# A gated recurrence in blocks of 32 tokens: dot products copied over DRAM, far reads without the last fold, a sixteen-token fold in two parts, and an unread product in the middle blocks

## The chip, the cores and the metric

One Trainium2 chip, one program on its 8 cores (NeuronCores), each with its own 2 of the 16 samples. A core has five engines that run their own queues of instructions and meet through semaphores: TensorE (matrix products, PE), VectorE (DVE), ScalarE (ACT), GpSimd (POOL) and SyncE (SP), which here only issues DMAs. The metric is the device time in microseconds of the slowest core.

## The reference

A decoder of two layers; every core runs all of it for its samples. The change touches only the first stage, the attention of layer 0, which is a recurrence over 128 tokens with a state of 128 x 128 for each of 16 heads:

```python
def step(S, xs):
    q_t, k_t, v_t, a_t, b_t = xs
    Sk = jnp.einsum('bhvk,bhk->bhv', S, k_t)
    S = a_t[..., None] * S - (b_t[..., None] * (Sk - v_t))[..., None] * k_t[:, :, None, :]
    o_t = jnp.einsum('bhvk,bhk->bhv', S, q_t)
    return (S, o_t)
```

`q`, `k` and `v` come from projections, a causal convolution over 4 tokens and a silu, `a` from a sigmoid (a decay for each row of the state and each token), `beta` from a sigmoid. The output is normalized, gated and projected. Behind it come cross-attention, a feed-forward with 4-bit weights, and in layer 1 attention, cross-attention and a mixture of experts.

## The kernel before

The state is never built. As `k` is a vector of 128 per head, what token t gets from an earlier token s is the dot product of their keys (or of query and key), times the decays between them, times the vector `u` of s. So the kernel computes all dot products first and then solves for `u` token by token. Its layout puts the 128 rows of the state on the partitions and the 32 lanes (2 samples x 16 heads) along the free axis.

The 128 tokens fall into `NB` = 4 blocks of `BL` = 32, a block into `STEPS` = 8 steps of `N` = 4 tokens, and 16 tokens (`CH`) are a chunk (m = 0 to 7, two for each block). Each step n of block k runs like this:

- VectorE, `base(k, n)`: what the last group gave (`p_urgent`, lifted by decays) is subtracted from `wanted`. Line 610 is `read_far`, 627 base 0, 632 the lifting, 638 the subtraction, which waits for a named fold of GpSimd.
- VectorE, `solve(k, n)`: six short instructions and one more (lines 648, 650, 665) that writes the aged `u` into `aged4` or `octet` and raises `fresh`.
- TensorE, `turn` and `near_matmuls`: the aged `u` is transposed (lines 1298, 1290), ScalarE copies it back (1173, 1175), and TensorE makes `p_urgent` (1316, 1322), which the next base waits for, and then the deferred products (1326, 1336; the sixteen-token ones at step 3 in 1331 and 1332).
- VectorE, `read_deferred`: deferred products times decays into `prod4`, `prod8`, `prod16` (678 to 692), GpSimd folds them into `wanted` (910, 932).

`wanted[:, 0]` is the side of the keys, `wanted[:, 1]` that of the queries. At step 4 the fold is called 16k for the keys and 16q for the queries.

What lies farther back than the block comes in through `past`, where GpSimd and ScalarE write the block's aged `u`. TensorE turns it (`far`, 1377), multiplies it with the dot products in `near_far` (1386), VectorE reads the result (`read_far`) ahead of base 0 of the next block, and GpSimd folds it (`fold_far`). For the middle blocks (k = 1, 2, called `old`) the still older blocks are aged by ScalarE, turned (1350) and multiplied (1363) during the steps. `occupy` (line 152) is a 512-column product whose result nobody reads.

GpSimd also makes the tables of decays (`tables`, `half_tables`, `late_tables`, `span`, lines 793 to 854), scales the pair products (`weights` 864 and 866, `query_weights` 875) and sums the queries' outputs (`query_sum`, 884 and 889). Its order is written out by hand in its loop over k.

SyncE's queue has an order written out by hand too. `gather(k)` collects the pair products of block k in DRAM with 14 DMAs, `load_pairs(m)` brings those of chunk m to all partitions (`a_rows_k`, `a_rows_q`), and `load_near_far(slot, j, k)` brings the dot products of block j with the tokens after it from the tile `dots` into `near_far`, with 8 DMAs, since `dots` has a block's 32 tokens on 32 partitions and `near_far` wants four groups of lanes on 4 x 32. Six such loads are made: three ahead of block 1, three later.

Of the kernel before, what the change touches and what calls it, by code (L numbers as in the profile page):

```python
# [215 lines left out]
def layer0_attention(nc, g, early):  # L216
# [17 lines left out]
    with ExitStack() as st:  # L234
# [6 lines left out]
        dots = s.sb("dots", [P, 2, H, 2, FAR])  # L241
# [6 lines left out]
        wo = dots.rearrange("p b h c t -> p (b h c t)")[:, 0:H * D].rearrange("p (h d) -> p h d", h=H)  # L248
# [58 lines left out]
        near_rows = nc.dram_tensor("near_rows", [T * ROW + 4 * ROW], F32, kind="Internal").ap()  # L307
        beta_dram = nc.dram_tensor("beta_rows", [H, N2], F32, kind="Internal").ap()
# [37 lines left out]
        near_far_loaded = [counts(f"near_far_loaded{i}", by=16) for i in range(NB - 1)]  # L346
        halved, copied_half = counts("halved"), counts("copied_half")
# [27 lines left out]
        for k in range(NB):  # L375
            mine = [(1, "8_1a"), (2, "8_1b"), (3, "8_2"), (3, "4_2"), (4, "4_3")] if k else []
            following = [(4, "4_0"), (5, "8_0a"), (5, "4_1"), (7, "8_0b")] if k + 1 < NB else []
            for n in range(STEPS):
                SPACES += [(k, name) for at, name in mine if at == n] + [(k + 1, name) for at, name in following if at == n]

        def spaced_by(k, n):

            if k == 0:
                return SPACES.index((0, "4" if n % 2 == 0 else f"8_{n // 2}")) + 1
            return SPACES.index((k, {0: "4_0", 1: "8_0b", 2: "4_1", 3: "8_1b", 4: "4_2", 5: "8_2", 6: "4_3"}[n])) + 1

        TURN_OLD, MULTIPLY_OLD = {2: (0,), 3: (1,), 4: (2, 3)}, {5: range(4), 6: range(4, 8)}

        READS = {1: ["4@1"], 2: ["8k@2", "8q@2"], 3: ["4@3"], 4: ["16k0", "16k1", "16q0", "16q1"], 5: ["4@5"], 6: ["8k@6", "8q@6"], 7: ["4@7"]}
        FOLDS = {1: ["4@1"], 2: ["8k@2", "8q@2"], 3: ["4@3"], 4: ["16k", "16q"], 5: ["4@5"], 6: ["8k@6", "8q@6"], 7: ["4@7"]}  # L390
# [39 lines left out]
        with nc.Block() as block:  # L430

            @block.sync
            def _(sp):
# [82 lines left out]
            def _(dve):  # L516
# [83 lines left out]
                def read_far(k, c):  # L600

                    if c == 0:
# [3 lines left out]
                        folded.wait(dve, folded_by(k - 1, "4@7"))  # L606
# [6 lines left out]
                def base(k, n):  # L613
# [20 lines left out]
                    name = {1: "far_k1" if k else None, 2: "far_k23" if k else None, 3: "8k@2", 4: "far_k47" if k else None, 5: "16k", 6: "16k", 7: "8k@6"}[n]  # L634
# [31 lines left out]

                def read_deferred(k, n):
# [11 lines left out]
                    elif n == 4:  # L679
                        if k > 0:  # L680
                            folded.wait(dve, folded_by(k - 1, "16q"))
# [3 lines left out]
                        for b in range(2):  # L685
                            prodded.rise(dve.tensor_tensor(prod16[b], p_defer16[b][:, 1], after[:, 1:CH + 1, lanes_of(b)], ALU.mult))
                    else:
                        last = (k, "16k") if n == 6 else (k - 1, "8q@6")
# [17 lines left out]
                for k in range(NB):  # L706
                    if k > 0:
                        read_far(k, 0)
                    for n in range(STEPS):
# [5 lines left out]
                        read_deferred(k, n)  # L715
                        if k == 0 and n < len(OCTETS):
# [1854 lines left out]
```

How the kernel before makes its waits and increments, by code:

```python
    def wait(self):  # L57
        self.eng.wait_ge(self.sem, self.k)
# [8 lines left out]
    def wait(self, eng, k):  # L67
        if k > 0:
            eng.wait_ge(self.sem, k * self.by)
# [53 lines left out]
    def statistics(self, dve):  # L123
        for b in range(B):
            dve.bn_stats(self.stats[:, b, :], self.g.x[:, b, :]).then_inc(self.seen, 1)
        for b in range(B):
            dve.wait_ge(self.seen, b + 1)
            dve.bn_aggr(self.mean_var[:, b, :], self.stats[:, b, :]).then_inc(self.aggregated, 1)
        dve.wait_ge(self.aggregated, B)
        dve.tensor_scalar(self.var_eps[:, :], self.mean_var[:, :, 1], EPS, None, ALU.add).then_inc(self.eps_added, 1)
# [1 line left out]
    def inverse_root(self, pool):  # L132
        pool.wait_ge(self.eps_added, 1)
        pool.tensor_tensor(self.rstd[:, :], self.var_eps[:, :], self.g.minus_half[:, :], ALU.pow).then_inc(self.rooted, 1)
# [1 line left out]
    def apply(self, dve, out, normed):  # L136
        dve.wait_ge(self.rooted, 1)
        for b in range(B):
            dve.tensor_scalar(out[:, b, :], self.g.x[:, b, :], self.mean_var[:, b, 0:1], self.rstd[:, b:b + 1],
                              ALU.subtract, ALU.mult).then_inc(normed, 1)
# [291 lines left out]
            @block.sync  # L432
# [72 lines left out]
                    load_pairs(m)  # L505
                early.load_cross0(sp)
                past_used.wait(sp, 4 * (NB - 1))
                wo_loaded.rise(sp.dma_start(wo, g.dram["a0_wo"]))
                sp.wait_ge(early.cross0_loaded, early.cross0_all)
                for p in range(2):
                    sp.wait_ge(w_loaded[p].sem, 16 * (H // 2))
```

## Time and profile before

| | |
|---|---|
| three timed runs | 755.28, 760.72, 798.51 us; median 760.72 |
| profiled execution | 756.99 us, span 754.8 us on the slowest core (4); the other cores 747.8 to 754.5 |
| busy share of the span | PE 80%, PE weight loads 56%, VectorE 55%, ScalarE 34%, GpSimd 35% |
| mean granted TensorE clock | 0.88 of full speed |
| DMA | 31728 packets, 48.75 MB, 65 GB/s over the span |
| the stretch that is edited | the recurrence, from 146 to 357 us, and the DMAs ahead of it |

The shares are means over stages that have different limits; what counts is which wait ends last in the stretch that is edited. A row of a timeline merges like instructions that follow each other (x8: eight of them), and its time runs from the first to the end of the last. The clock is given in parts of full speed: 1.00 is 2.4 GHz, 0.50 is 1.2 GHz.

### The profile page before, as it was taken

Reading aid. Unit: us, or ns where it says so; the run is one execution under the profiler, and the core shown is the slowest. Engines: PE = TensorE matmul, PEld = TensorE weight load, DVE = VectorE, ACT = ScalarE, POOL = GpSimd, SP = SyncE. Lnnn points to the kernel's source line nnn. Section 1 sums busy time; section 2 is a strip of 40 time slices with the busy share of each in tenths; the row PEclk is TensorE's granted clock in tenths of the full one; section 3 lists DMA queues with packets and bytes.
Section 4 is the critical chain, followed back from the end, with each engine's and each line's share of the span. In section 5 each row is a group of like instructions: output and inputs, shape, how many; then the busy total and the mean of one; then the engine's idle time right before and its main releaser. Section 6 shows DMA issues by size and latency. Waiting matters only on the chain. (4 is left out here: it accounts for less than half of the span.)

```text
span 754.8 us, 10711 instructions; the slowest of 8 cores (747.8 to 754.8 us)
## 1 busy us (share of the span) xinstructions
PE 600.9 (80%) x3520; PEld 425.2 (56%) x3520; DVE 413.5 (55%) x1235; ACT 259.9 (34%) x847; POOL 267.6 (35%) x336
## 2 busy tenths in 40 slices
PE   0999996877036757785559999899899699899997
PEld 0777775544025537553217666568656445577775
DVE  1488887476076586477494598721255556432222
ACT  1466665413024244211251377521134156121110
POOL 0144445667158868776455019100100300000000
PEclk9999998898656656658789999989999799999999
DMA  4364550141112022016001960088000000000000
GB/s 116 107 157 155 161 157 16 57 106 16 36 56 70 1 71 70 2 56 206 1 0 21 132 177 1 1 294 293 15 12 1 0 1 1 0 1 1 0 1 14
DMA packets 31728, 48.75 MB, mean 65 GB/s; under 512 B 19717, under 2 KB 25367, under 8 KB 30616
## 3 DMA queue, kind: packets, MB, share of 16 engines
q1 hardware_dynamic: 29338, 45.97, 22.0%
q10 hardware_dynamic: 2336, 2.11, 1.2%
q8 instruction: 28, 0.46, 0.3%
q14 instruction: 26, 0.21, 0.1%
HBM read 45.17 MB, written 1.39 MB: 62 GB/s over the span
## 5 line engine op out<-in xcount | busy, mean ns | idle before, releaser
L152 PE MATMUL bank<-g_ones 128*128 128x512 f32 x142 | 84.8, 722 | 7.5 <-PEq L98 7.1
L1264 PE MATMUL bank<-a_xnT,a_wbuf 128*128 128x256 f32 x320 | 74.2, 389 | 0.0
L531 DVE SCALAR_TENSOR_TENSOR a_acc<-bank,a_scalars,a_acc 128x254 f32<-128x254 f32 (+2 forms) x144 | 59.9, 468 | 17.4 <-ACT a_acc L1035 17.4
L1264 PEld LDWEIGHTS bank<-a_xnT,a_wbuf 128*128 128x128 f32 x320 | 61.2, 195 | 9.3 <-issue 0.8
L1150 ACT COPY a_kept_u<-bank 128x128 f32<-128x128 f32 x32 | 8.5, 265 | 117.0 <-DVE a_aged L665 76.3
L152 PEld LDWEIGHTS bank<-g_ones 128*128 128x128 f32 x142 | 29.0, 228 | 32.0 <-issue 28.6
L2285 DVE TENSOR_TENSOR e_hidden<-e_gated,bank 128x256 f32<-128x256 f32 x28 | 11.8, 422 | 61.6 <-PE bank L2347 61.5
L776 POOL TENSOR_TENSOR a_q<-a_acc,a_sig 128x256 f32<-128x256 f32 x16 | 15.5, 966 | 75.5 <-ACT a_sig L1076 75.5
L1298 PE MATMUL bank<-g_ident,a_aged 128*128 128x128 f32 x16 | 6.4, 402 | 40.9 <-DVE a_aged L665 40.9
L1035 ACT ACTIVATE a_acc<-bank,a_scalars 128x256 f32<-128x256 f32 x48 | 23.7, 561 | 39.9 <-POOL a_kb L782 35.4
L1723 ACT ACTIVATE w_moe_up<-w_moe_up,c_low 128x256 f32<-128x256 f32 x64 | 32.0, 500 | 12.7 <-DVE c_low L1612 12.7
L2301 ACT ACTIVATE e_gated<-bank 128x256 f32<-128x256 f32 x28 | 10.8, 384 | 71.0 <-PE bank L2339 68.8
L610 DVE TENSOR_TENSOR g_moe_down<-bank,a_from_block 128x256 f32<-128x256 f32 x24 | 13.0, 613 | 38.3 <-POOL g_moe_down L910 38.3
L910 POOL TENSOR_TENSOR g_moe_down<-g_moe_down,a_prod 128x128 f32<-128x128 f32 (+2 forms) x36 | 24.2, 671 | 26.4 <-DVE a_prod L691 16.3
L2353 PE MATMUL bank<-g_moe_down,e_hidden 128*128 128x256 f32 x112 | 31.4, 404 | 0.5 <-DVE e_hidden L2285 0.5
L1298 PEld LDWEIGHTS bank<-g_ident,a_aged 128*128 128x128 f32 x16 | 2.7, 169 | 49.5 <-DVE a_aged L665 48.7
L2029 ACT ACTIVATE c_probs<-c_probs,c_low 128x128 f32<-128x128 f32 x64 | 24.8, 389 | 14.1 <-DVE c_low L1948 14.0
L2339 PE MATMUL bank<-e_xnT,w_moe_gate 128*128 128x256 f32 x112 | 28.8, 380 | 0.0
L2339 PE MATMUL bank<-e_xnT,w_moe_up 128*128 128x256 f32 x112 | 28.8, 379 | 0.0
L754 DVE RECIPROCAL g_moe_down<-g_moe_down 128x512 f32<-128x512 f32 x8 | 26.5, 3329 | 1.5 <-ACT g_moe_down L1234 1.5
L2280 DVE TENSOR_TENSOR m_hidden<-m_gated,bank 128x256 f32<-128x256 f32 x16 | 6.7, 421 | 37.2 <-ACT m_gated L2301 37.2
L1290 PE MATMUL bank<-g_ident,a_octet 128*128 128x128 f32 x32 | 9.1, 378 | 21.7 <-DVE a_octet L665 21.7
(342 smaller groups left out, 1546.4 us busy)
## 6 DMA issues: line engine op xcount, KB each, us to landing
a_wbuf<-in_a_w SPq DMA_DIRECT2D x16, 640.0 KB, 4.2
a_rows_q<-pairs_q SPq DMA_DIRECT2D x8, 640.0 KB, 4.2
w_moe_gate<-in_e_wg SPq DMA_DIRECT2D x1, 3584.0 KB, 14.4
w_moe_up<-in_e_wu SPq DMA_DIRECT2D x1, 3584.0 KB, 25.2
g_moe_down<-in_e_wd SPq DMA_DIRECT2D x1, 3584.0 KB, 35.8
a_codes<-in_m_codes SPq DMA_DIRECT2D x16, 192.0 KB, 3.5
w_moe_gate<-in_m_scales SPq DMA_DIRECT2D x24, 128.0 KB, 10.2
a_rows_k<-pairs_k SPq DMA_DIRECT2D x7, 384.0 KB, 4.0
```

Of the source, the lines that this page charges most:

```text
L152: pe.matmul(bank[:, :], g.ones[:, :], bcast(g.ones[:, :], 1, BANK // P), start=True, stop=True)
L531: ins = dve.scalar_tensor_tensor(o, raw_of(h, c)[:, :, 0:T - lag], scalar(h, 4 * c + j), o, ALU.mult, ALU.add)
L610: prodded.rise(dve.tensor_tensor(prod_far[:, c, :, lanes], p_far[j][:, :, c].rearrange("p l x -> p x l"), from_block[:, c:c + BL, lanes], ...
L754: inverted.rise(dve.reciprocal(root[i % 2], root[i % 2]))
L776: pool.tensor_tensor(q_h[p][:, :, :], acc[p][:, 0], sig[p][:, 0], ALU.mult)
L910: folded.rise(pool.tensor_tensor(to, to, by, ALU.subtract))
L1035: return act.activation(acc[p][:, c], raw_of(h, c), ACT.Identity, bias=scalar(h, 12 + c), scale=scalar(h, 4 * c + 3))
L1264: ins = pe.matmul(o, w[:, c, i * P:(i + 1) * P], xnT[:, c, :], start=(c == 0), stop=(c == KT - 1))
L1723: ins = act.activation(probs[:, step % 3, h], probs[:, step % 3, h], ACT.Exp, bias=low[:, step % 3, h:h + 1], scale=-1.0, accum_out=sums[: ...
L2029: ins = act.activation(probs[:, step % 3, i], probs[:, step % 3, i], ACT.Exp, bias=low[:, step % 3, i:i + 1], scale=-1.0, accum_out=sums[: ...
L2339: ins = pe.matmul(p_gu[t % 3][:, o:o + N_TOK], w[:, c, t * P:(t + 1) * P], xnT[:, c, :], start=(c == 0), stop=(c == KT - 1))
L2353: ins = pe.matmul(p_acc[b][:, 0:D], hidden[:, t % 3, b * T:(b + 1) * T], wd[:, t, :], start=(t == 0), stop=(t == tiles - 1))
```

## The change

Four edits, in the diff below.

- **Dots over DRAM.** `dots` is laid out by groups of lanes, four DMAs (`store_dots`) copy it to a DRAM tensor, and `load_near_far` is one DMA from there. SyncE waits for the four stores (`dots_stored`) behind gather 1 and ahead of the three early loads, which now all stand ahead of gathers 2 and 3.
- **Far reads.** `read_far(k, 0)` waits for `q_started` of the block before and for its far fold, no more for its fold 4@7.
- **Sixteen-token fold.** Fold 16k is two folds of VectorE's product (16ka, 16kb) and base 5 waits for the first alone. The 256-column part of the product (for the queries) moves on TensorE from step 3 to the end of step 4 (`late_matmuls`), its read from step 4 to step 5 (`read_late`), its fold behind 4@5 (`fold_late`). ScalarE's second `start_query` and the last two copies of old blocks go to step 5, the products of all eight old groups to step 6. GpSimd's writes to `past` and `query_weights(2k)` change their places, VectorE's `query` goes from steps 0 and 1 to 1 and 3, and two of its `space8` go to the end of the block before.
- **Unread product.** In the middle blocks `occupy` runs in steps 0 to 5, where it ran in step 0 alone.

```diff
-        dots = s.sb("dots", [P, 2, H, 2, FAR])
+        dots = s.sb("dots", [P, 4, 8, 2, FAR])
...
+        dots_dram = nc.dram_tensor("dots_rows", [NB - 1, 4, BL, 16, FAR], F32, kind="Internal").ap()
...
+                def store_dots():
+
+                    for i in range(4):
+                        dots_stored.rise(sp.dma_start(dots_dram[:, i].rearrange("j t g x -> j t (g x)"), dots[0:FAR, i].rearrange("p g c t -> p (g c t)")))
+
                 def load_near_far(slot, j, k):
 
-                    for i in range(4):
-                        for c in range(2):
-                            source = dots[j * BL:(j + 1) * BL, :, i::4, c, k * BL:(k + 1) * BL].rearrange("p b q x -> p (b q) x")
-                            near_far_loaded[slot].rise(sp.dma_start(near_far[i * BL:(i + 1) * BL, slot, :, c], source))
+                    source = dots_dram[j].rearrange("i t g x -> (i t) g x")[:, :, k * BL:(k + 1) * BL]
+                    near_far_loaded[slot].rise(sp.dma_start(near_far[:, slot].rearrange("p g c x -> p (g c) x"), source))
...
                 gather(0)
                 load_pairs(0)
                 load_pairs(1)
+                store_dots()
+                gather(1)
+                dots_stored.wait(sp, 4)
                 load_near_far(0, 0, 0)
-                gather(1)
                 load_near_far(1, 0, 1)
+                load_near_far(2, 1, 2)
                 for k in range(2, NB):
                     gather(k)
-                load_near_far(2, 1, 2)
...
                         spanned.wait(dve, k)
-                        folded.wait(dve, folded_by(k - 1, "4@7"))
+                        q_started.wait(dve, 2 * (k - 1))
+                        if k > 1:
+                            folded.wait(dve, folded_by(k - 1, "far_k47"))
...
+                def read_late(k):
+
+                    late_made.wait(dve, k + 1)
+                    if k > 0:
+                        folded.wait(dve, folded_by(k - 1, "16q"))
+                    for b in range(2):
+                        prodded.rise(dve.tensor_tensor(prod16[b], p_defer16[b][:, 1], from_half[:, 1:CH + 1, lanes_of(b)], ALU.mult))
...
+                        if n == 5:
+                            read_late(k)
...
-                        if k > 0 and n in (0, 1):
-                            query(2 * k - 1, (2 * n, 2 * n + 1))
-                        if k > 0 and n in (1, 2):
-                            space8(k, 1, slice(n - 1, n))
+                        if k > 0 and n in (1, 3):
+                            query(2 * k - 1, (n - 1, n))
+                        if k > 0 and n == 2:
+                            space8(k, 1, slice(1, 2))
...
                     if n == 4:
-                        q_started.wait(pool, 2 * k)
-                        fold(k, "16k", wanted[:, 0, x + N:x + CH], prod8[:, :], "16k1")
-                        prodded.wait(pool, read_by(k, "16q1"))
-                        for b in range(2):
-                            to = wanted[:, 1, x:x + CH, lanes_of(b)]
-                            ins = pool.tensor_tensor(to, to, prod16[b], ALU.subtract)
-                        folded.rise(ins)
+                        fold(k, "16ka", wanted[:, 0, x + N:x + 2 * N], prod8[:, 0:N], "16k1")
+                        fold(k, "16kb", wanted[:, 0, x + 2 * N:x + CH], prod8[:, N:], "16k1")
...
+                def fold_late(k):
+
+                    q_started.wait(pool, 2 * k)
+                    prodded.wait(pool, read_by(k, "16q1"))
+                    folded.wait(pool, folded_by(k, "16q") - 1)
+                    for b in range(2):
+                        to = wanted[:, 1, CH:, lanes_of(b)]
+                        ins = pool.tensor_tensor(to, to, prod16[b], ALU.subtract)
+                    folded.rise(ins)
...
-                    query_weights(2 * k)
                     fold_near(k, 4)
                     ripen(k, 4)
+                    query_weights(2 * k)
                     if far:
                         ripened.wait(pool, 4 * k + 3)
                         tables(2 * k + 2)
-                        fresh.wait(pool, STEPS * k + 4)
+                    fold_near(k, 5)
+                    fold_late(k)
+                    fold_keys(k, 6)
+                    if far:
+                        fresh.wait(pool, STEPS * k + 7)
                         for e in range(2):
                             write_past(k, octet[:, e], from_half[:, CH], 8 * e)
-                    fold_near(k, 5)
-                    fold_keys(k, 6)
-                    if far:
-                        fresh.wait(pool, STEPS * k + 6)
                         ripened.wait(pool, 4 * k + 4)
...
-        TURN_OLD, MULTIPLY_OLD = {2: (0,), 3: (1,), 4: (2, 3)}, {5: range(4), 6: range(4, 8)}
+        TURN_OLD, MULTIPLY_OLD = {2: (0,), 3: (1,), 4: (2, 3)}, {6: range(8)}
...
+                def late_matmuls():
+
+                    for b in range(2):
+                        ins = defer16(b, 1, 0)
+                    late_made.rise(ins)
...
                         near_matmuls(k, n)
+                        if n == 4:
+                            prodded.wait(pe, read_by(k, "16k1"))
+                            late_matmuls()
...
-                        else:
+                        if not old or n in (0,1,2,3,4,5):
                             occupy(pe, g, p_turn, 1)
```

## Rows read from the trace of the kernel before

**Rows 1.** Waits, the run: engine, tile, line, waited for; total us, times, longest.
```profile
DVE g_moe_down L610 <- POOL g_moe_down L910: 38.3, 3, 25.8
...
POOL a_rows_k L864 <- DMA a_rows_k<-pairs_k: 20.4, 2, 19.2
```

**Rows 2.** Timeline of SyncE's queue, 155 to 202: start us, us, line, operation, count.
```profile
155.04 6.09 SPq L474 DMA_DIRECT2D a_near_far<-a_dots  x8
...
170.99 5.26 SPq L474 DMA_DIRECT2D a_near_far<-a_dots  x8
176.30 3.98 SPq L459 DMA_DIRECT2D pairs_k<-near_rows  x6
...
195.70 5.25 SPq L474 DMA_DIRECT2D a_near_far<-a_dots  x8
201.06 0.53 SPq L482 DMA_DIRECT2D a_rows_k<-pairs_k  x1
```

**Rows 3.** Timeline of GpSimd, 184 to 207; in brackets: idle before and its releaser.
```profile
184.46 1.26 POOL L854 TENSOR_TENSOR a_from_block<-a_from_block,a_from_half 128x512 f32<-128x512 f32 x1 [0.23 <-POOL a_from_half L811]
204.94 0.85 POOL L864 TENSOR_TENSOR a_rows_k<-a_rows_k,a_decay 128x256 f32<-128x256 f32 x1 [19.22 <-DMA a_rows_k<-pairs_k]
205.74 0.45 POOL L866 TENSOR_TENSOR a_rows_k<-a_rows_k,a_ends 128x128 f32<-128x128 f32 x1
```

**Rows 4.** Timeline of VectorE: the hole, block 1's step 4, the next hole.
```profile
209.75 2.16 DVE L610 TENSOR_TENSOR g_moe_down<-bank,a_from_block 128x256 f32<-128x256 f32 x4 [25.84 <-POOL g_moe_down L910]
212.04 0.30 DVE L627 TENSOR_TENSOR bank<-g_moe_down 128x128 f32<-128x128 f32 x1
...
216.36 1.16 DVE L702 TENSOR_TENSOR a_rows_q<-a_rows_q,a_kept_u 128x512 f32<-128x512 f32 x2
...
237.93 0.62 DVE L684 TENSOR_TENSOR a_prod<-bank,a_from_half 128x192 f32<-128x192 f32 x2 [2.40 <-PE bank L1332]
...
240.77 0.29 DVE L638 TENSOR_TENSOR bank<-g_moe_down,bank 128x128 f32<-128x128 f32 x1 [0.68 <-POOL g_moe_down L910]
...
262.43 2.16 DVE L610 TENSOR_TENSOR g_moe_down<-bank,a_from_block 128x256 f32<-128x256 f32 x4 [6.58 <-POOL g_moe_down L910]
```

**Rows 5.** DMAs: packets, MB, share in 137:141.3, in 540:562; 544:548; `a_scalars`.
```profile
q1 hardware_dynamic: 144, 1.05, 59.4%
...
q1 hardware_dynamic: 36, 0.49, 5.7%
...
544.00:548.00 4.00, 3.33 (x17) 2.75 (x16) 0.00 (x0) 0.59 (x1) 0.00 (x0) 1.00 0.12 50
...
a_scalars<-in_a_w SPq DMA_DIRECT2D x1, 128.0 KB, 4.5
```

**Rows 6.** Timeline of TensorE, blocks 1 to 3: sixteen-token, far, old, unread products.
```profile
233.84 1.06 PE L1331 MATMUL bank<-a_spaced,a_uT 128*128 128x256 f32 x2
...
256.48 2.42 PE L1386 MATMUL bank<-a_near_far,a_pastT 32*128 32x64 f32 x64
...
304.68 3.69 PE L1363 MATMUL bank<-a_near_far,g_moe_down 32*128 32x64 f32 x64
308.31 2.08 PE L152 MATMUL bank<-g_ones 128*128 128x512 f32 x2
...
338.12 0.59 PE L1331 MATMUL bank<-a_spaced,a_uT 128*128 128x256 f32 x2
```

**Rows 7.** Timeline of GpSimd in block 1, 235 to 258.
```profile
235.26 1.18 POOL L875 TENSOR_TENSOR a_rows_q<-a_rows_q,a_decay 128x384 f32<-128x384 f32 x1
...
239.47 1.27 POOL L910 TENSOR_TENSOR g_moe_down<-g_moe_down,a_prod 128x384 f32<-128x384 f32 x1 [1.92 <-ACT g_moe_down L1166]
...
256.39 1.26 POOL L854 TENSOR_TENSOR a_from_block<-a_from_block,a_from_half 128x512 f32<-128x512 f32 x1 [0.22 <-issue]
```

**Rows 8.** Windows: PE, PEld, DVE, ACT, POOL busy; PEclk, DMA share, GB/s.
```profile
245.00:250.00 5.00, 4.55 (x43) 3.95 (x43) 3.42 (x12) 0.84 (x3) 4.69 (x9) 0.50 0.00 0
...
340.00:345.00 5.00, 3.17 (x13) 1.50 (x11) 3.41 (x11) 1.06 (x3) 5.00 (x7) 1.00 0.54 157
```

More of the change, by code:

```diff
@@ L346, in layer0_attention @@
         near_far_loaded = [counts(f"near_far_loaded{i}", by=16) for i in range(NB - 1)]
+        dots_stored, late_made = counts("dots_stored", by=16), counts("late_made")
         halved, copied_half = counts("halved"), counts("copied_half")
@@ L375, in layer0_attention @@
         for k in range(NB):
-            mine = [(1, "8_1a"), (2, "8_1b"), (3, "8_2"), (3, "4_2"), (4, "4_3")] if k else []
-            following = [(4, "4_0"), (5, "8_0a"), (5, "4_1"), (7, "8_0b")] if k + 1 < NB else []
+            mine = [(2, "8_1b"), (3, "8_2"), (3, "4_2"), (4, "4_3")] if k else []
+            following = [(4, "4_0"), (5, "4_1"), (7, "8_0"), (7, "8_1a")] if k + 1 < NB else []
             for n in range(STEPS):
@@ L632, in base @@
                     lifted.rise(dve.tensor_tensor(p_u, p_urgent, start_of(k, n)[:, 0:N], ALU.mult))
[L634 removed]
+                    name = {1: "far_k1" if k else None, 2: "far_k23" if k else None, 3: "8k@2", 4: "far_k47" if k else None, 5: "16ka", 6: "16kb", 7: "8k@6"}[n]
                     if name:
@@ L684, in read_deferred @@
                             prodded.rise(dve.tensor_tensor(prod8[:, :, lanes_of(b)], p_defer16[b][:, 0, N:CH], after[:, N:CH, lanes_of(b)], ALU.mult))
-                        for b in range(2):
-                            prodded.rise(dve.tensor_tensor(prod16[b], p_defer16[b][:, 1], after[:, 1:CH + 1, lanes_of(b)], ALU.mult))
                     else:
-                        last = (k, "16k") if n == 6 else (k - 1, "8q@6")
+                        last = (k, "16kb") if n == 6 else (k - 1, "8q@6")
                         if last[0] >= 0:
@@ L938, in fold_near @@
                         fold_queries(k, n)
+                def fold_late(k):
+                    q_started.wait(pool, 2 * k)
+                    prodded.wait(pool, read_by(k, "16q1"))
[4 more added lines that the diff above has]
+                    folded.rise(ins)
                 def fold_keys(k, n):
@@ L1194, in _ @@
                             first_turned_out.rise(act.copy(uT16[:, :, :], p_past[0][:, 0:2 * P].rearrange("p (b v) -> p b v", b=2)))
-                        if k > 0 and n in (1, 4):
-                            start_query(k, n // 3)
+                        if k > 0 and n in (1, 5):
+                            start_query(k, n // 5)
                         if k > 0 and n == 2:
@@ L1200, in _ @@
                             age_past(k, n)
-                        if old and n in (3, 4):
-                            for i in (2 * n - 6, 2 * n - 5):
+                        if old and n in (3, 5):
+                            for i in (n - 3, n - 2):
                                 copy_old(k, i)
@@ L1302, in turn, with defer16 @@
                     turned.rise(ins)
+                def defer16(b, c, lo):
+                    o = p_defer16[b][:, c, lo:]
+                    pe.matmul(o, uT16[:, b], spaced8[0][:, b, c, 8 + lo:], start=True, stop=False)
+                    return pe.matmul(o, uT8[:, b], spaced8[1][:, b, c, lo:], start=False, stop=True)
+                def late_matmuls():
+                    for b in range(2):
+                        ins = defer16(b, 1, 0)
+                    late_made.rise(ins)
                 def near_matmuls(k, n):
@@ L1328, in near_matmuls @@
                         for b in range(2):
-                            for c, lo in ((0, N), (1, 0)):
-                                o = p_defer16[b][:, c, lo:]
-                                pe.matmul(o, uT16[:, b], spaced8[0][:, b, c, 8 + lo:], start=True, stop=False)
-                                ins = pe.matmul(o, uT8[:, b], spaced8[1][:, b, c, lo:], start=False, stop=True)
+                            ins = defer16(b, 0, N)
                     else:
@@ L1355, in multiply_old @@
                     past_out.wait(pe, 4 * k)
-                    near_far_loaded[1].wait(pe, 8 * k)
+                    near_far_loaded[1].wait(pe, k)
                     if k > 1:
-                        near_far_loaded[2].wait(pe, 8)
+                        near_far_loaded[2].wait(pe, 1)
                     for j in range(k):
@@ L1379, in far @@
                             block_turned.rise(ins)
-                    near_far_loaded[0].wait(pe, 8 * (k + 1))
+                    near_far_loaded[0].wait(pe, k + 1)
                     first_turned_out.wait(pe, k + 1)
```

19 lines of the change are left out of this document (8 added, 11 removed).

## The prediction

> **What bounds the kernel now.** I looked first for the stretch that the edited functions fill. It is the recurrence of layer 0, from about 146 to 357 us of the 754.8 us span. Its four blocks of 32 tokens run one after the other and the next stage starts behind the last, so what a block gives back the kernel gets. Then I read who waits for whom. Two rows stand out [rows 1]: GpSimd waits 19.2 us at once for key pairs (`a_rows_k`), and VectorE waits three times for GpSimd's last fold, 38.3 us in all and 25.8 us at once. The two long waits are one hole, between block 0 and block 1.
>
> The SyncE queue says why [rows 2]. From 155.04 us it issues small DMAs without a pause: 8 of `load_near_far(0, 0, 0)`, 14 of gather 1 (until 170.99), 8 again, 28 of gathers 2 and 3 (176.30 to 195.70, 19.4 us), 8 more, and at 201.06 the pairs that GpSimd wants, which land at 204.94 [rows 3]. The queue is bound by issues, not by bytes. GpSimd had been ready at 184.46 + 1.26 = 185.7 us. After the landing come `weights` (until 206.2), the query fold, the query weights and fold 4@7, and only then may `read_far` start, at 209.75 [rows 3, 4].
>
> Each middle block has a smaller hole at its end: 6.58 us ahead of 262.43, and by the total of rows 1 another 38.3 - 25.8 - 6.6 = 5.9 us one block later. In step 4 VectorE stands 2.40 us for the sixteen-token product and then 0.68 us for fold 16k [rows 4]. TensorE's granted clock is often the lower of its two levels there, 1.2 GHz: 0.50 in 245 to 250 us, against 1.00 in the same steps of block 3 [rows 8].
>
> **Dots over DRAM.** It removes 24 issues, 6.09 + 5.26 + 5.25 = 16.6 us of SyncE ahead of the pairs [rows 2]. It adds 4 stores, 3 loads and a wait. A plain issue takes 0.5 us (0.53 in the 201.06 row), so the 7 cost 3.5 us. A load is now 2048 pieces of 128 bytes in one DMA. The nearest row is `a_scalars`, 2048 pieces of 64 bytes from DRAM, down in 4.5 us [rows 5]; I take 0.5 us of issue and 4.5 to land. Were issue to grow with the pieces, a load would cost what its eight did, 5.3 us: the upper bound.
>
> The wait, `dots_stored`, is the disputed term. Behind it on SyncE are the three loads, gathers 2 and 3 and the pairs of chunk 2. The stores carry 4 x 96 rows of 6144 B = 2.36 MB, and how long that takes depends on how many of the 16 DMA engines take part. The 128-row store of `near_rows` has 144 packets, one extra for each of 16 engines. The 34-row load of `experts_ones` has 36, two extra, with a DMA share of 0.12 = 2/16 and 50 GB/s [rows 5]. So the outermost slices are dealt out in equal numbers (34 = 2 x 17), at 25 GB/s for each engine. In the new store the two sides differ: 96 partitions in SBUF, but 3 blocks in DRAM, since the view of one `i` of `dots_dram` leaves a gap between blocks (`j t (g x)`). The rows bound it by 3 engines (75 GB/s, 31 us) and 16 (400 GB/s, 6 us). I take 3, the only count above 1 that deals out the DRAM side equally.
>
> The Trainium skill ("DMA: Bandwidth & Descriptors", section "Why a DMA increments its semaphore by 16 and not by 1") states it as a rule: a DMA uses the largest number of engines up to 16 that divides the slowest dimension of both sides. By it this store gets 3 engines and the sum below stands; a split by the source's 96 rows alone would give the first rival. The two packet counts agree with it; no row here has sides that differ.
>
> With 3 engines: the pair rows issued just before (two of 655 KB and one of 393 KB by their shapes, 4 us at 400 GB/s) hold the engines until about 158, the stores end at 158 + 31 = 189. Gather 1, issued by 155.0 + 2 + 9.9 = 166.9, covers only the first part. Then 1.5 us for three loads and 19.4 us for two gathers: pairs issued at 209.9, down 3.9 us later at 213.8, `weights` to 215.1, and block 1 solves, since nothing else is ahead of it by then (below). Today it solves from 212.04 + 0.30 = 212.3 [rows 4]. **Cost: +2.8 us.** With 16 engines the stores are down by 164, the wait is free, the pairs are issued at 166.9 + 1.5 + 19.4 = 187.8, down at 191.7, and solving starts at 193.0: -19.3 us.
>
> **Far reads that skip the last fold.** In block 1 the stretch from 206.2 to 212.04 leaves the path (counted above: `read_far` runs while GpSimd waits). In blocks 2 and 3 `read_far` now follows GpSimd's `span`, which ends at 256.39 + 1.26 = 257.65, instead of starting at 262.43: 4.8 us at most [rows 4, 7]. What is late next is TensorE, whose far products of block 1 end at 258.9 [rows 6]: 3.5 us if nothing else moves.
>
> **Fold split and late product.** Only the 192-column half of the sixteen-token product stays ahead of VectorE; the 256-column half goes to step 4. At 1.2 GHz its matmuls take 1.06 us each, at 2.4 GHz 0.59, in two overlapping pairs for each of two samples [rows 6]: about 3.4 and 1.7 us. VectorE waited 2.40 + 0.68 us for product and fold. I take 2.5 us off step 4 in blocks 1 and 2, and 1.6 in block 3, where the clock is up. The two query products in step 0 (1.16 us at 216.36, no idle behind them [rows 4]) go to step 1, where VectorE idles: 1.0 us off each of blocks 1 to 3. GpSimd's stretch from fold 16k to the end of `span`, 239.47 to 257.65 without a break, gets longer by `query_weights(2k)` (235.26 to 237.55, 2.3 us [rows 7]), which had its place ahead of it. It starts 3.4 us sooner: 2.1 of the wait, 1.0 of the queries, 0.9 of `start_query`, less 0.6 for the unread product in step 1. TensorE pays: in step 4 it has the late product (1.7 or 3.4 us), the old transposes and the unread product ahead of the next turn, where VectorE's solve lasts 2.7 us. The turn of step 5 is late by 1 us at 2.4 GHz, by 4 at 1.2.
>
> **Unread product and moved old products.** In a middle block steps 1 to 5 get one more 512-column matmul, up to 2.1 us at 1.2 GHz (308.31 row [rows 6]) and half at 2.4. It also keeps TensorE busy. All eight groups of old products now come in step 6, on the path to `past_used`: at 1.2 GHz 3.7 us more there in block 2 (304.68 row, four groups [rows 6]) and half of that in block 1; step 5 gets as much back. Which end holds hangs on the clock.
>
> With it up GpSimd sets the end: a block gains 3.4 - 2.3 + 4.8 = 5.9 us. With it down TensorE does: the far products of block 1 end 5.1 us later (3.3 of late and unread products, 1.9 of old ones) and 3.5 of that falls into the hole, +1.6; in block 2, 6.9 less 1.1, +5.8. I take -5 and -4, near the first end, as block 3, which has the unread product in every step, held 1.00 in its steps 4 and 5 [rows 8]; and -2.5 for block 3 (1.0 + 1.6, less 0.1).
>
> **The sum.** 2.8 - 5 - 4 - 2.5 = -8.7 us. The profiled execution took 757.0 us, 2.2 more than its span, so the forecast is 748.3 us. The timed runs put that 757.0 between 755.3 and 760.7, and I don't move it. Some 2% (15 us) is what a measurement of this kernel can tell from no change.
>
> **Rivals.**
> - *The store runs on all 16 engines.* The gap gives 19.3 instead of costing 2.8: 757.0 - 19.3 - 11.5 = 726.2 us. For it: 96 source rows are a multiple of 16. Against: the 34-row load kept to its own divisor. Chance 0.22.
> - *TensorE bounds the middle blocks at 1.2 GHz*, the slower side. The place is step 4, late and unread product and transposes against 2.7 us of solving, and then step 6; it decides once the clock is down in steps 4 to 6. 2.8 + 1.6 + 5.8 + 1 (block 3) = +11.2, 768 us. For it: the 0.50 of block 1 [rows 8]. Against: more work on TensorE there. Chance 0.12.
> - *The change does nothing that it seems to*: late and unread products eat the gains of the blocks and the store costs its 2.8: 760 us. Chance 0.08.
> - The forecast, 748.3 us (738 to 758 by its bounds): 0.58.
>
> **Range.** 724 to 764: it takes in the first rival and leaves out the second. Faster by over 2% (under 742): the first rival and a fifth of the forecast's spread, 0.34. Within 2%: 0.58. Slower: 0.08, the part of the second rival that gets past 772 us.
>
> **What would show it.** SyncE idle for some 22 us on `dots_stored`, at a DMA share near 3/16, and the pairs of chunk 2 issued near 210 us; near 188 the engine count was wrong. GpSimd's one long wait grows to about 28 us and VectorE's wait for the last fold goes. From `read_far` to `read_far` 46 to 49 us, against 52.7 (209.75 to 262.43), and a higher clock there; if `read_far` waits for TensorE, the second rival is at work. A late step 5 in every block would put the late product's price above mine.

## The result and the profile after

| | before | after |
|---|---|---|
| median of the timed runs | 760.13 us | 753.8 us (20 runs) |
| ratio after to before | 1 | 0.994, 95% interval 0.992 to 0.996 |
| profiled execution, span of the slowest core (4) | 754.8 us | 752.5 us |
| HBM written | 1.39 MB | 3.75 MB |

The change takes 0.6% off, some 4 us; 748.3 us (-8.7 on the profiled run, -12 on this median) was forecast. The sign came as forecast and the blocks gained a little more than forecast, but the gap ahead of block 1 cost three times its forecast and took back two thirds of that gain. On some chips of the experiments one die or both ran at a lower granted clock, so where no ratio is given below, the verdict rests on stretches of the trace, and the last column of the table below leaves the slowed cores out.

Most readings below are of three stretches, cut at the start of the first `a_aged` of each block (line 665 before, 674 after, VectorE), and, ahead of them, two times counted from the issue of the query pairs of chunk 0 on SyncE (the row `a_rows_q<-pairs_q` at 150.77 us after, 153.72 before, on core 4). That issue wanders by up to 15 us between cores and runs, ahead of every edited DMA, so it is the zero that lets runs be compared. Means over the 8 cores, us:

| kernel | pairs of chunk 2 issued | first aged of block 1 | block 1 | block 2 | rest of the span |
|---|---|---|---|---|---|
| before | 47.4 | 60.4 | 52.8 | 52.7 | 436.6 |
| after | 62.6 | 69.2 | 48.2 | 48.5 | 432.7 |
| e1_store16 | 42.0 | 48.5 | 48.2 | 48.7 | 433.3 |
| e2_no_dram | 46.8 | 53.4 | 48.6 | 48.8 | 432.1 |
| e3_dram_alone | 61.6 | 74.4 | 52.2 | 53.1 | 435.5 |
| e4_dram16_alone | 42.9 | 55.9 | 52.4 | 53.0 | 435.7 |
| e6_fold_wait | 61.5 | 74.3 | 51.5 | 51.8 | 432.5 |
| e9_gather_first | 68.3 | 74.9 | 48.4 | 47.9 | 432.5 |
| e8_keys_early | 40.4 | 54.2 | 50.0 | 48.8 | 431.6 |
| e1_8 | 20.6 | 42.1 | 48.5 | 48.4 | 432.3 |
| e2_8 | 18.8 | 41.6 | 47.5 | 48.9 | 431.6 |
| b8_keys_early | 18.7 | 43.2 | 52.3 | 52.7 | 436.0 |
| e1_87 | 20.4 | 45.9 | 50.9 | 51.4 | 432.6 |
| e5_no_unread | 61.8 | 68.3 | 48.6 | 49.2 | 431.8 |

After against before: the gap ahead of block 1 is 8.8 us longer, block 1 4.6 shorter, block 2 4.2, the rest 3.9. That is -3.9, the difference of the mean spans (752.2 to 748.3). The rest is 435.5 to 436.6 in every run built from the kernel before and 431.6 to 433.3 in every run built from the change, so its gain does not come from the trip over DRAM, which e2_no_dram and e2_8 lack.

SyncE's queue after, core 4 (start us, us, line, operation, count), which answers to [rows 2]:

```profile
152.09 13.66 SPq L474 DMA_DIRECT2D dots_rows<-a_dots  x4
165.79 13.43 SPq L461 DMA_DIRECT2D pairs_k<-near_rows  x6
179.26 7.31 SPq L461 DMA_DIRECT2D pairs_q<-near_rows  x8
191.26 3.98 SPq L479 DMA_DIRECT2D a_near_far<-dots_rows  x3
195.28 5.29 SPq L461 DMA_DIRECT2D pairs_k<-near_rows  x6
...
215.23 0.38 SPq L487 DMA_DIRECT2D a_rows_k<-pairs_k  x1
```

The four stores are not 2 us of issuing but 13.66; the gather behind them, 9.8 us before, takes 20.8. SyncE hardly idles on `dots_stored` (191.26 less 186.57, 4.7 us): it stood inside its issues instead. The windows of the same time (PE, PEld, DVE, ACT, POOL busy; PEclk, DMA share, GB/s) show how few engines work:

```profile
155.00:160.00 5.00, 4.55 (x14) 2.92 (x14) 3.51 (x13) 0.68 (x3) 2.19 (x4) 0.51 0.88 229
160.00:165.00 5.00, 3.70 (x21) 2.74 (x20) 2.83 (x12) 0.86 (x3) 1.38 (x3) 1.00 0.22 91
165.00:170.00 5.00, 3.92 (x17) 2.40 (x15) 3.86 (x16) 1.16 (x4) 2.89 (x5) 1.00 0.19 79
170.00:175.00 5.00, 3.35 (x19) 1.86 (x17) 3.89 (x16) 1.74 (x4) 4.60 (x9) 1.00 0.20 81
```

A share of 0.19 to 0.20 is 3/16 and a little from the gather; 2.36 MB at 81 GB/s are 29 us. From 150 to 160 us some 1.6 MB were moved, and the pair rows issued ahead of the store are 1.7 MB, so the store's own transfer starts near 160. GpSimd ([rows 3]) and VectorE ([rows 4]) in that hole:

```profile
187.14 1.25 POOL L869 TENSOR_TENSOR a_from_block<-a_from_block,a_from_half 128x512 f32<-128x512 f32 x1 [0.23 <-POOL a_from_half L826]
218.84 0.85 POOL L879 TENSOR_TENSOR a_rows_k<-a_rows_k,a_decay 128x256 f32<-128x256 f32 x1 [30.45 <-DMA a_rows_k<-pairs_k]
```

```profile
198.91 2.19 DVE L619 TENSOR_TENSOR g_moe_down<-bank,a_from_block 128x256 f32<-128x256 f32 x4 [12.84 <-PE bank L1416]
...
220.14 0.26 DVE L657 TENSOR_TENSOR a_step_prod<-a_rows_k,bank 128x96 f32<-128x96 f32 x1 [18.60 <-POOL a_rows_k L881]
```

GpSimd's one wait for pairs grew from 19.2 to 30.5 us; the far reads are done long before. The other waits that answer to [rows 1] (engine, tile, line, waited for; total us, times, longest): VectorE's 38.3 us for the last fold are gone. It waits 18.6 us for the scaled key pairs instead (the 220.14 row), and 12.8 at once for the far products of block 0, which stood behind the near-far rows. Its wait for fold L925 grew to 6.1 us (2.4 before, L638), the one for L1355 shrank to 7.6 (11.1 before, L1322).

```profile
DVE g_moe_down L619 <- PE bank L1416: 18.4, 3, 12.8
...
DVE bank L641 <- PE bank L1355: 7.6, 6, 2.0
...
DVE bank L647 <- POOL g_moe_down L925: 6.1, 3, 2.9
```

Inside block 1 the waits of 2.40 and 0.68 us of step 4 [rows 4] are gone; the late product holds up the turn of step 5 instead. The last line is the longest wait for a fold, 8k@6 in block 2:

```profile
243.04 0.61 DVE L699 TENSOR_TENSOR a_prod<-bank,a_from_half 128x192 f32<-128x192 f32 x2
...
250.86 0.30 DVE L641 TENSOR_TENSOR bank<-bank,a_from_mid 128x128 f32<-128x128 f32 x1 [1.96 <-PE bank L1355]
...
304.44 0.30 DVE L647 TENSOR_TENSOR bank<-g_moe_down,bank 128x128 f32<-128x128 f32 x1 [2.90 <-POOL g_moe_down L925]
```

The end of block 1, in TensorE's, GpSimd's and VectorE's rows:

```profile
263.07 2.01 PE L1416 MATMUL bank<-a_near_far,a_pastT 32*128 32x64 f32 x64
264.11 1.26 POOL L869 TENSOR_TENSOR a_from_block<-a_from_block,a_from_half 128x512 f32<-128x512 f32 x1 [0.22 <-issue]
265.56 2.19 DVE L619 TENSOR_TENSOR g_moe_down<-bank,a_from_block 128x256 f32<-128x256 f32 x4 [3.04 <-PE bank L1416]
```

The bracket names TensorE, but `read_far` also waits for GpSimd's `span` (L869). The far products end at 265.08, `span` at 265.37, and the read starts 0.19 us behind `span`. It does so, 0.18 to 0.19 us behind, on seven of the eight cores, where the two ends lie within 0.3 us of each other; on core 2 `span` was done 1.7 us before the read, and TensorE ends the wait. At the end of block 2 it is `span` on four cores and TensorE on four.

### The profile page after: what moved, and what is told of

The parts are those of the page before. It is cut to its first block and busy times, and to the rows that moved or that the text cites. A ratio compares the mean times of both kernels' runs of the same rounds, so it can differ in the third digit from the quotient of the medians.

```text
span 752.5 us, 10724 instructions; the slowest of 8 cores (745.9 to 752.5 us)
## 1 busy us (share of the span) xinstructions
PE 603.0 (80%) x3540; PEld 419.2 (56%) x3540; DVE 419.8 (56%) x1232; ACT 260.2 (35%) x847; POOL 268.5 (36%) x340
## 3 DMA queue, kind: packets, MB, share of 16 engines
HBM read 46.74 MB, written 3.75 MB: 67 GB/s over the span
## 5 line engine op out<-in xcount | busy, mean ns | idle before, releaser
L152 PE MATMUL bank<-g_ones 128*128 128x512 f32 x162 | 99.6, 736 | 7.5 <-PEq L98 7.1
L152 PEld LDWEIGHTS bank<-g_ones 128*128 128x128 f32 x162 | 33.8, 234 | 33.0 <-issue 29.6
L2318 DVE TENSOR_TENSOR e_hidden<-e_gated,bank 128x256 f32<-128x256 f32 x28 | 11.8, 421 | 61.5 <-PE bank L2380 61.5
L657 DVE TENSOR_TENSOR a_step_prod<-a_rows_k,bank 128x96 f32<-128x96 f32 (+2 forms) x96 | 21.2, 220 | 24.0 <-POOL a_rows_k L881 18.6
L925 POOL TENSOR_TENSOR g_moe_down<-g_moe_down,a_prod 128x128 f32<-128x128 f32 (+1 forms) x40 | 23.6, 590 | 20.4 <-DVE a_prod L704 8.8
L1654 DVE COPY c_probsT<-bank 128x512 f32<-128x512 f32 x32 | 22.1, 690 | 6.3 <-PE bank L1811 5.5
```

Source lines behind the costliest of these rows:

```text
L152: pe.matmul(bank[:, :], g.ones[:, :], bcast(g.ones[:, :], 1, BANK // P), start=True, stop=True)
L657: chain.did(dve.tensor_tensor(step_prod[:, i:], rows_k[:, m % 2, gr, at:at + left], bcast(p_u[:, i], 1, left), ALU.mult))
L925: folded.rise(pool.tensor_tensor(to, to, by, ALU.subtract))
L1654: dve.tensor_copy(probsT[:, u % 2], p_turned[u % 2][:, :].rearrange("p (h c t) -> p h c t", h=2, c=2))\
```

## The experiments

The theory from the traces (A): the gap is long because the store goes out on 3 engines and SyncE's queue, in order, stands behind it, with the key pairs last of all. The rivals: the trip over DRAM costs whatever the number of engines; or another edit lengthens the gap.

**1. Store on 16 engines** (e1_store16).

```diff
-for i in range(4):
-    dots_stored.rise(sp.dma_start(dots_dram[:, i].rearrange("j t g x -> j t (g x)"), dots[0:FAR, i].rearrange("p g c t -> p (g c t)")))
+for j in range(NB - 1):
+    source = dots[j * BL:(j + 1) * BL].rearrange("p i g c t -> p i (g c t)")
+    dots_stored.rise(sp.dma_start(dots_dram[j].rearrange("i t g x -> t i (g x)"), source))
```

> The changed kernel with its store of the dot products cut the other way: three transfers, one for each block j, whose slowest dimension is 32 tokens on both sides ("i t g x -> t i (g x)"), in place of four transfers whose slowest dimension is 3 on the DRAM side. Bytes, pieces and everything else stay. Theory A (the gap before block 1 is long because the store runs on 3 engines, fills their queues and so holds up SyncE's issuing of the store and of the gather behind it): the issues fall back to some 0.5 us each, the share of the DMA engines rises above 0.5 while the store runs, the pairs of chunk 2 are issued at about 188 in place of 215, and the time falls by 19 to 25 us against the changed kernel, to 728 to 735. Rival B (the trip over DRAM itself is what costs, the write and the wait for its end, whatever the number of engines): no more than 5 us come back, 748 to 754. Rival C (a faster store delays the block-0 solve and the pair loads beside it): block 0 ends later than 188.4 and the time stays above 740.

The best run took 738.3 us beside 760.7 for the kernel before on that chip (-22). Windows on core 0 (whose zero is 4 us later):

```profile
165.00:170.00 5.00, 4.48 (x19) 2.99 (x18) 2.53 (x11) 0.69 (x3) 1.00 (x3) 0.68 1.03 394
```

Same bytes, 394 GB/s in place of 81. The pairs go out 20.6 us sooner and block 1 starts 20.7 us sooner. Block 0 ends no later: GpSimd's `span`, its last instruction ahead of the pairs, ends 35.5 us behind the zero on core 4, 37.6 in the change. So A holds against B and C, though the time is above the 728 to 735 that I expected. But the pairs were issued 42.0 us after the zero, not at the 188 us (37) that I expected, since gather 1 still stalls behind a full engine (core 0):

```profile
156.38 3.52 SPq L475 DMA_DIRECT2D dots_rows<-a_dots  x3
159.94 4.02 SPq L461 DMA_DIRECT2D pairs_k<-near_rows  x6
164.00 11.00 SPq L461 DMA_DIRECT2D pairs_q<-near_rows  x8
175.05 3.57 SPq L480 DMA_DIRECT2D a_near_far<-dots_rows  x3
```

**2. The change without the trip** (e2_no_dram): `dots` in its old layout, eight loads a slot, SyncE's old order; all else kept.

```diff
-store_dots()
-gather(1)
-dots_stored.wait(sp, 4)
 load_near_far(0, 0, 0)
+gather(1)
 load_near_far(1, 0, 1)
-load_near_far(2, 1, 2)
 for k in range(2, NB):
     gather(k)
+load_near_far(2, 1, 2)
```

> The changed kernel without the copy over DRAM: the old layout of the dot products, the eight loads a slot and the old order of SyncE; the far reads, the sixteen-token split, the queries, the old products in step 6 and the unread product stay. Theory A (the steps of the blocks gained 10.6 us and the gap lost 7.7): the gap is that of the kernel before (aged of block 1 at about 214, perhaps a few us earlier where far reads no longer wait for the last fold), so 749 less 0 to 3, 742 to 750. Rival B (the gains of the blocks depend on near-far rows that land early): blocks 1 and 2 take over 51 us each and the time is 754 to 760.

743.8 us beside 760.7. The pairs are issued at 46.8, about as before, and the blocks keep their gain but for 0.4 and 0.3 us. The trip as written costs 15.8 us. Theory A.

**3. The trip alone**, added to the kernel before: on 3 engines (e3_dram_alone) and on 16 (e4_dram16_alone).

> The kernel before with the copy over DRAM alone (four stores on the DRAM side's dimension of 3, one load a slot, SyncE's order of the change), nothing else of the change. Theory A: aged of block 1 comes 8 to 13 us later than in the kernel before (it keeps the wait for the last fold), the blocks take 52.7 as before, the time is 768 to 774. Rival B (part of the 7.7 us in the gap comes from another part of the change): the gap grows by under 4 us and the time is 760 to 764.

> The kernel before with the copy over DRAM alone, in three stores with a slowest dimension of 32 on both sides. Theory A (engines, not the trip): the pairs of chunk 2 are issued at about 188 in place of 199, the time is 742 to 748. Rival B (the trip costs whatever the number of engines): 757 to 765.

On 3 engines 778.9 us beside 760.7, worse than I expected: pairs and block 1 both 14 us later, and no fold wait to win back. On 16 engines 753.6, between the ranges of A and B: the pairs go 4.5 us sooner, where I had expected 11. Gather 1 takes 14.9 us of SyncE there (core 4) in place of 9.8, and the three loads 3.25 in place of 1.5. Runs 1 to 3 agree: the trip costs 14 to 16 us on 3 engines and brings 4.5 to 5 on 16.

**4. Gather 1 ahead of the store** (e9_gather_first), the store still on 3 engines.

```diff
-store_dots()
 gather(1)
+store_dots()
```

> The changed kernel with the gather of group 1 issued ahead of the store, the store still on 3 engines. Theory A (the gather took 20.8 us to issue because the store's pieces stood in the queues of the engines that it shares): the gather takes 9 to 11 us again, the store's issues take 13 us or more, the store ends at 190 to 196 as its 29 us of transfer decide, and the pairs of chunk 2 are issued at 214 to 219: no gain. Rival B (the gather is slow because of the pair rows ahead of it, not the store): the gather takes 18 us or more here too and the pairs are issued at 224 or later.

SyncE, core 4, whose zero is at 146.80:

```profile
148.12 3.94 SPq L461 DMA_DIRECT2D pairs_k<-near_rows  x6
152.10 5.67 SPq L461 DMA_DIRECT2D pairs_q<-near_rows  x8
157.82 9.20 SPq L474 DMA_DIRECT2D dots_rows<-a_dots  x4
192.00 3.40 SPq L479 DMA_DIRECT2D a_near_far<-dots_rows  x3
```

The gather takes 9.6 us again, so it was the store that had held it. The store's issues take 9.2 us, less than the 13 that I expected. The near-far loads start 45.1 us after the zero instead of 39.0: the store begins later and its bytes decide. The pairs leave 68.3 us after the zero, 5.7 later than in the change. 758.3 us in its one run: no gain, A.

**5. Key pairs of chunk 2 issued early**, with the store on 3 engines (e8_keys_early) and on 16 (e1_8).

```diff
 gather(1)
+load_keys(2)   # waits for gather 1, then rows_k of chunk 2; its rows_q stay where they were
 dots_stored.wait(sp, 4)
```

> The changed kernel, its store of the dot products still on 3 engines; only the load of the key pairs of chunk 2 is taken out of its place behind the gathers of groups 2 and 3 and issued right behind the gather of its own group, ahead of the wait for the store. Theory A (what the gap costs is SyncE's order: the key pairs stand behind the stalled store, its wait and two gathers that nobody needs yet): they are issued at about 187 in place of 215, and the first solve of block 1 waits for the near-far rows instead (far products at 195 to 199, far reads to 201), so aged of block 1 comes at 203 to 206 on core 4 in place of 221.8 and the time falls by 14 to 18 us against the changed kernel. Rival B (the key pairs' own transfer, or GpSimd's weights, or the query pairs decide, and they don't come sooner): aged no earlier than 215 and under 6 us come back. Rival C: the transfer of the key pairs beside the store delays the store by its own 1.6 MB or so, which gives back 2 to 5 us of A's gain.

> Both: the store in three transfers with a slowest dimension of 32 on both sides, and the key pairs of chunk 2 issued right behind the gather of their group. Theory A (engines and order are two separate costs): near-far rows land before 182, key pairs before 180, so nothing of SyncE stands between block 0, whose last GpSimd instruction ends at 188.4, and block 1: aged of block 1 at 190 to 194 on core 4, the time 25 to 30 us under that of the changed kernel. Rival B (the gathers of groups 2 and 3 now stand between the key pairs of chunk 2 and the query pairs of chunk 2, and block 1 waits for those): aged comes at 190 to 194 but block 1 takes 53 us or more in place of 48, and a third of the gain goes back.

The ratios to the kernel before are 0.980 (0.976 to 0.983) and 0.960 (0.955 to 0.964), against 0.994 for the change: 1.4% (some 11 us) and 3.4% (26 us) below it, where 14 to 18 and 25 to 30 us were expected. SyncE in e8_keys_early, core 4, zero at 158.05:

```profile
159.37 11.28 SPq L474 DMA_DIRECT2D dots_rows<-a_dots  x4
...
198.88 0.33 SPq L486 DMA_DIRECT2D a_rows_k<-pairs_k  x1
199.26 4.58 SPq L479 DMA_DIRECT2D a_near_far<-dots_rows  x3
```

Even so the pairs leave only 40.4 us after the zero: gather 1's own copies land no sooner than the store, and the near-far loads follow without a pause. The two gathers are out of the way, and block 1 starts 15.0 us sooner; 1.8 go back in block 1, whose next key pairs are issued 12.5 us behind the first aged in place of 9.6, since the gathers now stand there. In e1_8 the pairs leave at 171.00 and the near-far rows behind them; then nothing of SyncE is late. Block 0's own end decides: its `span` ends at 187.29, its far products at 187.31:

```profile
187.49 2.21 DVE L627 TENSOR_TENSOR g_moe_down<-bank,a_from_block 128x256 f32<-128x256 f32 x4 [2.54 <-PE bank L1424]
```

This is the best version measured: 727.6 us median where the kernel before took 757.0 on that chip, 4% less.

**6. The same order without the trip** (e2_8), and in the kernel before (b8_keys_early): `load_keys(2)` right behind `gather(1)`, nothing else.

> The changed kernel without the copy over DRAM (old layout, eight loads a slot from SBUF), and with the key pairs of chunk 2 issued right behind the gather of their group. Theory A (the copy over DRAM buys nothing: with the order mended, block 1 starts as soon as block 0 ends, with or without it): aged of block 1 at 190 to 194, the blocks 48 to 49, the time within 4 us of the kernel that has the store on 16 engines and the same order (727.6), 724 to 732. Rival B (one load a slot in place of eight is worth something, through SyncE's queue at the block's turn): block 1 or 2 takes 51 us or more, the time is 734 or more.

> The kernel before with that one reordering alone: key pairs of chunk 2 issued right behind the gather of group 1, nothing else. Theory A (SyncE's order held the gap of the kernel before too, and the far reads' wait for the last fold keeps some 6 us of it): aged of block 1 at 195 to 199 in place of 210 (mean of the cores), blocks of 52.7 as before, the time 11 to 15 us less, 742 to 748 where the kernel before has 757. Rival B (the gap of the kernel before is held by something beside the pairs, near-far rows or block 0): under 6 us.

Without the trip block 1 starts at 41.6 us against 42.1 with it, and the blocks are alike (47.5 and 48.9 against 48.5 and 48.4). Its best run, 737.4 us, lies above the 724 to 732 that I expected and was set by two cores; the spans of the six others, 718 to 723 us, are those of seven cores of e1_8 (718 to 724). So the copy over DRAM is worth nothing that shows, even on 16 engines, once the order is right. In the kernel before, the reordering alone brings block 1 17.2 us forward, and the mean span of the cores falls from 752.2 to 735.5 us: four times what the whole change gave. Its fastest run is 743.8 us. I had expected less (11 to 15), as I thought that the fold wait would keep 6 us; it kept 1.1 to 1.6, as GpSimd, with no pairs to wait for, reaches the fold soon after block 0 ends.

**7. The wait for the last fold** put back (e6_fold_wait).

```diff
-if k > 1:
-    folded.wait(dve, folded_by(k - 1, "far_k47"))
+folded.wait(dve, folded_by(k - 1, "4@7"))
```

> The changed kernel with the wait of the far reads for the last fold of the block before (4@7) put back. Theory A (that wait is worth 6.4 us in the gap, where GpSimd does the fold only behind the weights of the late pairs, and little in blocks 2 and 3, where TensorE's far products end last): from the issue of the key pairs of chunk 2 to aged of block 1 it is 12 to 13 us in place of 6.5, and the two block to block times stay under 50 (0 to 2 us longer each). Rival B (the far reads gain in every block, as predicted up to 4.8 each): block to block times of 51 to 53.

One run, 766.0 us. From the pairs' issue to the first aged it is 12.8 us in place of 6.6: theory A for the gap. The blocks took 51.5 and 51.8: rival B for the blocks. The waits of core 4 name it:

```profile
DVE g_moe_down L618 <- POOL g_moe_down L924: 51.2, 3, 36.5
```

So 3.3 us of each block's 4.6 and 4.2 are this edit, and 1.3 and 0.9 are the other edits together: the split, the moved queries and products, and the unread product, which run 9 puts at 0.3 and 0.8. How the others share what is left, and the 3.9 us of the rest of the span, was not tried.

**8. GpSimd's tables behind fold 8k@6** (e1_87), on top of e1_8, for the new 2.90 us wait.

```diff
-if far:
-    ripened.wait(pool, 4 * k + 3)
-    tables(2 * k + 2)
 fold_near(k, 5)
 fold_late(k)
 fold_keys(k, 6)
+if far:
+    ripened.wait(pool, 4 * k + 3)
+    tables(2 * k + 2)
```

> The kernel with the store on 16 engines and early key pairs, in which GpSimd also makes the tables of chunk 2k+2 (some 5 us) behind the key fold 8k@6 in place of ahead of the folds of step 5. Theory A (the wait of VectorE for 8k@6, 2.90 us in block 2 and 0.64 us in block 1, is GpSimd's order and no work that is missing): block 2 takes 1 to 2.5 us less, the time 1 to 3 us less than 727.6. Rival B (the tables come late instead and the far reads or the first weights of the next block wait for them): the blocks take 48 to 50 us as before and the time is 727 to 731.

Rival B, and a worse one than I had drawn: the blocks take 50.9 and 51.4. The wait for 8k@6 went, but GpSimd writes `past` later, and TensorE's turns wait for that (core 0):

```profile
235.66 1.51 PE L1414 MATMUL bank<-g_ident,a_past 128*128 128x128 f32 x6 [6.34 <-POOL a_past L984]
```

and the far reads behind them:

```profile
242.23 2.19 DVE L627 TENSOR_TENSOR g_moe_down<-bank,a_from_block 128x256 f32<-128x256 f32 x4 [9.08 <-PE bank L1423]
```

In e1_8 the longest of those waits on core 0 is 3.1 us.

**9. Without the unread product** in steps 1 to 5 of the middle blocks (e5_no_unread).

```diff
-if not old or n in (0,1,2,3,4,5):
+if not old or n == 0:
     occupy(pe, g, p_turn, 1)
```

> The changed kernel without the unread product in steps 1 to 5 of the middle blocks (step 0 keeps it, as in the kernel before). Theory A (it holds the granted clock at 1.00 through a stretch in which VectorE waits for TensorE's products after each solve): blocks 1 and 2 take 1 to 3 us longer each and the granted clock there shows more 0.50. Rival B (it does nothing for the time, as VectorE's and GpSimd's chain sets the steps): each block within 0.5 us, the time within 1 us of 753.8, the clock lower or not. Rival C (it stands in TensorE's queue ahead of the next turn): the blocks take 0.5 to 1 us less.

The blocks are 0.3 and 0.8 us longer, less than the cores differ by (47.6 to 49.5 for block 1 of the change): between A and B, nearer to B. The clock does change. Core 7, windows that start 12.4 us (without) and 12.3 us (with) behind the first aged of block 1:

```profile
238.00:248.00 10.00, 7.73 (x30) 6.56 (x30) 8.45 (x27) 5.96 (x27) 7.97 (x12) 0.51 0.16 50
248.00:258.00 10.00, 6.61 (x40) 5.24 (x43) 7.88 (x27) 4.02 (x11) 9.19 (x16) 0.83 0.47 117
```

```profile
228.00:238.00 10.00, 8.30 (x38) 5.74 (x38) 8.53 (x27) 6.52 (x27) 8.12 (x13) 0.81 0.17 44
238.00:248.00 10.00, 7.91 (x78) 5.81 (x79) 7.12 (x27) 3.69 (x9) 9.27 (x16) 1.00 0.48 123
```

With it the level is 0.81 and 1.00, without it 0.51 and 0.83, and the block hardly notices: GpSimd is busy 8.0 to 9.3 of each 10 us in both, and at the end of block 1 `read_far` starts 0.2 us behind GpSimd's `span` on six of the eight cores, though on five of these TensorE's far products had ended 1.8 to 1.9 us before `span`. At the end of block 2 `read_far` starts 0.1 us behind TensorE's far products on every core, which fits the 0.8 us there.

## Why the prediction fell short

- **What bounds the kernel**: right. The gap hangs on SyncE's order, as b8_keys_early shows.
- **The number of engines**: right. 3, at 81 GB/s (75 forecast), against the first rival's 16. The Trainium skill's rule ("DMA: Bandwidth & Descriptors", section "Why a DMA increments its semaphore by 16 and not by 1"), the largest number up to 16 that divides the slowest dimension of both sides, gives 3 for 96 against 3 and 16 for 32 against 32; the shares of 0.20 in the change and 1.03 in e1_store16 agree.
- **The gap, "+2.8"**: wrong, and this is the step that failed. The pairs of chunk 2 were put at 209.9 us and left at 215.23. From the zero the miss is larger, as the zero itself came 2.95 us early on core 4: 64.5 us where 209.9 - 153.7 = 56.2 were forecast. Term by term: (a) "The stores end at 189", 35.3 us behind the zero: the near-far loads began at 40.5, +5.2. The transfer took what I gave it (29 to 30 us against 31), but it began late: the pair rows ahead were to hold the engines until 158, 4.3 us behind the zero, at 400 GB/s; the windows show 229 GB/s at most, and they are not through before 160, 9.2 us behind it. The trace of the kernel before could have told: 283 GB/s in 155 to 160 and 106 in 160 to 165. (b) "1.5 us for three loads": 4.02, +2.5. (c) The two gathers: 19.95 against 19.4, +0.5. The sum is 8.2, less 2.95 of luck with the zero, 5.3. Behind the pairs the path is 0.4 shorter than I had it, so the first aged of block 1 is 7.7 us late on core 4, where 2.8 was forecast; over all cores it is 8.8 from the zero.
- **"0.5 us" for each store's issue, "2 + 9.9" for stores and gather**: wrong by 22.6 us (34.5 from the first store to the last copy, in place of 11.9), though nearly all of it lies beside the store's own transfer: SyncE idled 4.7 us on `dots_stored`, not the 22 that I gave as a sign. It decided nothing here, and it did in e1_store16, e4_dram16_alone and my 726.2 us for the first rival: the gather, which I let run free, is held by the store.
- **Far reads**: 3.3 us a block by e6_fold_wait, where the forecast used 4.8 (3.5 if TensorE ended them). That `span` sets the end of a block with the clock up is borne out by 265.37 to 265.56 at block 1's end, and on half of the cores at block 2's. The sign that I gave for the second rival, `read_far` waiting for TensorE, was a poor one: the profile names TensorE there, and the rival's cost did not come. In the gap the edit is worth 6.2 us, which the forecast counted (5.8).
- **Blocks "-5", "-4", "-2.5"**: -4.6, -4.2, and -3.9 for block 3 with all behind it (-2.04 on core 4 up to the first product behind the recurrence). Their sum, -12.7 in the mean of the cores, beside -11.5. The division was partly luck: the far reads gave less than their 4.8, and the rest of the span more than its 2.5 for reasons that no run here separates.
- **The late product** delays the turn of step 5 as said, by 2 us in block 1 (forecast: 1 at the high clock, 4 at the low). A wait that I had not named is fold 8k@6, 2.90 us in block 2, behind GpSimd's tables.
- **The unread product**: the clock rose in the middle of the blocks, as I took it. That TensorE bounds the blocks once the clock is down (the second rival) hardly showed: 0.3 us in block 1, 0.8 in block 2.

The question that I did not ask was the better one: the key pairs that everybody waits for need only gather 1. I priced the queue in its given order.

## What to carry to other kernels

On an engine that issues DMAs in order, look first for what the late consumer really needs and what stands ahead of it in the queue without being needed: one moved load was worth 17 us here, the rewritten transfers nothing. Look at the outermost dimension of both sides of a copy between two layouts: 32 and 32 moved 394 GB/s here, 96 and 3 only 81. And price the stall of what is issued behind it, not only its transfer. When a wait is removed from a pair of engines, as with the tables, follow what the delayed engine writes next. And where an instruction waits for several engines, compare its start with the end of each of them before believing the one that a wait list names.

## What the runs showed of the hardware that was not expected

- **Issues behind a large DMA took several times longer.** A store's issue took 3.4 us (13.66 for 4), a gather's small copy 2.2 us (13.43 for 6) in place of 0.66 (3.94 for 6 in e9_gather_first), while the engines that carry the store were busy for 29 us. With the store on 16 engines the same copies still took 11.00 us for 8 against 5.25.
- **The issue behind a load of 2048 pieces was the long one.** On core 4 after, one near-far load takes SyncE 0.57 us and the key pairs behind it 3.06 us (4.5 behind each of two later loads, 0.43 elsewhere):

```profile
243.35 0.57 SPq L479 DMA_DIRECT2D a_near_far<-dots_rows  x1
244.02 3.06 SPq L487 DMA_DIRECT2D a_rows_k<-pairs_k  x1
```

  Three in a row take 3.98 us. Neither the 0.5 us that I took nor the 5.3 of eight loads is the price.
- **A small DMA behind the store landed no sooner than the store.** In e8_keys_early (mean of the cores) the wait for gather 1 ends 40.4 us after the zero, where the change, with the same store, has the end of the store at 39.0, though by e9_gather_first the gather alone is issued in 9.6. Part of that is its slow issuing; the last copy then took another 5.0 us (core 4: issued by 193.89, the wait over at 198.88), where it took 1.2 in e1_8.
